# Attention scores of depth 64: even and odd heads in the two halves of the matmul array

## The chip, the cores and the metric

One core of a Trainium2 chip (trn2) runs the whole kernel. The metric is the device time of one execution in microseconds (us); the profile is one further execution, recorded instruction by instruction. TensorE (PE) does the matmuls, and loading their weights has a row of its own (PEld); VectorE is DVE, ScalarE is ACT, GpSimd is POOL, and SP issues most of the DMAs.

## The reference, cut to what matters

The layer has 16 sequences of 512 tokens of width 128, with 16 heads of 8 channels each:

```
qkv = x @ w_qkv                        # [16, 512, 3*128]
scores = q @ k.T / sqrt(8)             # for each sequence and head: 512 x 512
attn = softmax(scores) @ v             # [16, 16 heads, 512, 8]
x = layernorm(x + attn @ w_out)
x = layernorm(x + moe(x))              # 8 experts, top 2, capacity 320, with a fallback
```

The change touches the attention alone. The kernel computes the scores with operands in bf16, but to the accuracy of fp32: q and k are each split into three bf16 parts, and all 3 x 3 products of parts of the 8 channels are summed, which makes the depth of a score matmul 72. The softmax subtracts a row's maximum; it stays the same function when that maximum is slightly off.

## The kernel before

**Passes and units.** Each of the 16 sequences is a pass `b`. A pass has 16 units `u`; unit u does four heads (group g = u // 4) for one tile of 128 keys (t = u % 4). The passes 0, 1, 14 and 15 are written out, and the others run in a hardware loop of two passes a turn.

**Two matmuls a score.** Each score is computed twice. First `score_max` (L349) writes a tile of 128 queries x 512 keys of one head into one of three banks of `max_ps`; DVE takes the maximum of each row (`maximum`, L565). Twelve heads later the maxima, negated, transposed and split into three bf16 parts, stand as three more rows below the 72 rows of q, against rows of ones below k. `score_exp` (L364) then multiplies 75 rows, transposed (128 keys x 512 queries), into one of three banks of `exp_ps`, and ACT takes the exponential (`exps`, L444) into `probs`. A unit has four matmuls of each kind, written E0 to E3 and M0 to M3 here. A bank is written again only when it has been read: E(n) waits for the exponential of E(n-3), M(n) for the maximum of M(n-3) (`before_bank`). So E3 of a unit waits for the first exponential of the same unit.

**The order on PE.** PE takes its instructions in the order in which they are written. A unit is E0 M0 E1 E2 M1 E3 M2 M3 (`ORDER`), then at most one task, then `pv` of the unit before (L375: for each of the four heads, fp32, probs against v with a column of ones, in the four column quarters of the array). The tasks (`AT`) are: transposes of x (unit 1), the normalisation of a group of heads (2, 9, 11, 14), the transpose of the attention's output (3), the maxima's transpose (4 and 12), projections q, k, v (5, 7, 10) and the output projection (6). Units 0, 8, 13 and 15 have none. In units 1, 5, 9 and 13 ACT copies the finished `pv_ps` between its second and third exponential (`e_raw`, L497), and pv waits for that copy.

**The stacks.** `parts_to_dram` writes the bf16 parts to DRAM, and `stack_load` (L190) reads them back as q_stack and k_stack, 72 rows x 16 heads x 512, in two halves of eight heads with one DMA each. `rows` (L198) puts the three rows of maxima below q with three DMAs a half, each a single row of 8 KB. All of these are on SP's queue, in an order written out by hand. `LEAD = 12`: a unit computes the maxima of the head that is 12 heads ahead. In pass 15 there is no next sequence, so its units 4 to 15 have no maxima.

## Time and profile before

| | |
|---|---|
| median of 3 runs | 1180.23 us (1176.9 to 1180.76) |
| the profiled execution | 1184.51 us, span 1182.8 us |
| its mean granted TensorE clock | 0.965 |
| the prologue, up to the first E0 | 62.12 us |
| the 16 passes, first E0 to first E0 of unit 15 of pass 15 | 62.12 to 902.35 us |
| PE, DVE, ACT busy over the span | 91%, 74%, 64% |

The span runs from the first to the last instruction of the profiled execution. Its own time is 1.7 us above its span and 4.3 us above the median, so a change of the span is added to either. A busy share says how much of the time an engine had an instruction running; matmuls overlap their neighbours, so PE's is not a measure of how full the array is.

### The profile page before, as it was taken

The page shows a single profiled execution, that of the slowest core. Times are in us where ns is not written, and L with a number is a line of the kernel's source. Part 1 is how long each engine was busy: PE and PEld are TensorE (multiplying, and loading weights), DVE is VectorE, ACT ScalarE, POOL GpSimd, SP SyncE. Part 2 cuts the span into 40 slices and gives each one's busy share as a digit, 9 for nine tenths or more (in the row PEclk, how much of TensorE's full clock was granted, in tenths as well). Part 3 has the DMA queues.
Part 4 walks back from the last instruction along what each step waited for, and adds up shares of the span by engine and source line. Part 5 has one row for each costly group of instructions (what it writes and reads, how often), then busy time and mean ns, then how long its engine had stood idle before and what let it go on. Part 6 is the DMA issues. An engine that isn't in the chain of part 4 may idle for free. (4 is left out here: it accounts for less than half of the span.)

```text
span 1182.8 us, 21523 instructions
## 1 busy us (share of the span) xinstructions
PE 1071.7 (91%) x6008; PEld 459.5 (39%) x6008; DVE 878.4 (74%) x1853; ACT 756.3 (64%) x1471; POOL 262.4 (22%) x225
## 2 busy tenths in 40 slices
PE   4899999999999999999999999999996997679970
PEld 1123333333333333343333334333322565567650
DVE  4878788887888787888888788888842569983116
ACT  2057778776877778687877878777775653124324
POOL 3101102020202012020202102020000013768655
PEclk9999999998999999999999999999998899889995
DMA  4704251433324151523424251432000830023246
GB/s 134 224 20 136 74 149 56 128 104 78 120 60 137 43 163 57 139 84 96 122 59 135 78 145 51 129 101 71 11 2 0 249 116 1 1 65 90 26 86 216
DMA packets 91672, 110.96 MB, mean 94 GB/s; under 512 B 10321, under 2 KB 80209, under 8 KB 86993
## 3 DMA queue, kind: packets, MB, share of 16 engines
q1 hardware_dynamic: 86608, 103.36, 30.7%
q0 software_dynamic: 4992, 6.82, 3.0%
q8 instruction: 25, 0.41, 0.1%
q14 instruction: 47, 0.38, 0.1%
HBM read 57.53 MB, written 51.84 MB: 92 GB/s over the span
## 5 line engine op out<-in xcount | busy, mean ns | idle before, releaser
L565 DVE TENSOR_REDUCE neg_max<-max_ps 128x1 f32<-128x512 f32 x1024 | 656.5, 682 | 157.8 <-PE max_ps L349 157.6
L444 ACT ACTIVATE probs<-exp_ps 128x512 f32<-128x512 f32 x1024 | 542.7, 604 | 204.4 <-PE exp_ps L364 193.4
L349 PE MATMUL max_ps<-k_stack,q_stack 72*128 72x512 bf16 x1024 | 362.7, 394 | 5.9 <-DMA k_stack<-qk_rows 5.1
L364 PE MATMUL exp_ps<-q_stack,k_stack 75*128 75x512 bf16 x1024 | 352.2, 386 | 10.2 <-ACT probs L444 10.2
L375 PE MATMUL pv_ps<-probs,v_ones 128*32 128x512 f32 x2048 | 275.5, 610 | 4.6 <-ACT out_raw L497 2.9
L364 PEld LDWEIGHTS exp_ps<-q_stack,k_stack 75*128 75x128 bf16 x1024 | 99.2, 98 | 372.7 <-ACT probs L444 287.3
L243 POOL TENSOR_TENSOR rest<-whole,part 128x512 f32<-128x512 f32 x32 | 36.9, 1153 | 580.0 <-ACT whole L459 580.0
L349 PEld LDWEIGHTS max_ps<-k_stack,q_stack 72*128 72x128 bf16 x1024 | 99.7, 97 | 96.1 <-DVE neg_max L565 30.9
L1135 ACT ACTIVATE hidden<-h_ps,fb_sb 128x512 f32<-128x512 f32 x64 | 43.7, 688 | 45.5 <-PE h_ps L981 45.5
L375 PEld LDWEIGHTS pv_ps<-probs,v_ones 128*32 128x32 f32 x2048 | 40.6, 108 | 79.1 <-ACT probs L444 32.6
L981 PE MATMUL h_ps<-x1T,fw_sb 128*128 128x512 f32 x128 | 66.6, 650 | 0.7 <-ACT x1T L1116 0.7
L995 PE MATMUL y_ps<-fw_sb,hidden 128*128 128x128 f32 x512 | 63.3, 281 | 1.5 <-ACT y_fb L1140 1.5
L995 PEld LDWEIGHTS y_ps<-fw_sb,hidden 128*128 128x128 f32 x512 | 61.6, 197 | 7.1 <-issue 6.2
L248 POOL TENSOR_TENSOR part<-rest,part 128x512 bf16<-128x512 f32 x32 | 36.9, 1156 | 83.1 <-ACT part L466 83.1
L258 POOL TENSOR_TENSOR z_stage<-z,attn_out 128x512 f32<-128x512 f32 x16 | 20.3, 1267 | 117.3 <-ACT attn_out L489 117.3
L1140 ACT COPY y_fb<-y_ps 128x512 f32<-128x512 f32 x16 | 9.4, 585 | 57.7 <-PE y_ps L995 57.7
L300 PE MATMUL misc_ps<-xT,w_qkv 128*128 128x512 f32 x64 | 36.9, 660 | 7.7 <-ACTq L461 6.3
L916 POOL DMA_INDIRECT sum_rows<-gathered,to_row x24 | 36.8, 1534 | 19.4 <-DMA sum_rows<-gathered,to_row 10.9
L928 POOL TENSOR_TENSOR gatheredT<-gatheredT,parts 128x1152 bf16<-128x1152 bf16 x8 | 33.4, 4179 | 28.2 <-DVE gatheredT L1331 28.2
L322 PE MATMUL misc_ps<-ident,out_raw 128*128 128x128 f32 x256 | 38.5, 272 | 0.7 <-ACT out_raw L497 0.7
L497 ACT COPY out_raw<-pv_ps 128x512 f32<-128x512 f32 x64 | 37.9, 592 | 1.2 <-PE pv_ps L375 1.2
L897 POOL TENSOR_TENSOR y_fb<-y_fb,fb_sb 128x512 f32<-128x512 f32 (+1 forms) x16 | 25.4, 1661 | 56.3 <-ACT y_fb L1140 56.3
(163 smaller groups left out, 844.8 us busy)
## 6 DMA issues: line engine op xcount, KB each, us to landing
qk_rows<-part SPq DMA_DIRECT2D x96, 384.0 KB, 3.9
q_stack<-qk_rows SPq DMA_DIRECT2D x32, 576.0 KB
k_stack<-qk_rows SPq DMA_DIRECT2D x32, 576.0 KB
x_stage<-in_L_attn_x POOLq DMA_DIRECT2D x16, 256.0 KB, 4.3
z<-in_L_attn_x SPq DMA_DIRECT2D x16, 256.0 KB, 8.3
x_rows<-z SPq DMA_DIRECT2D x16, 256.0 KB, 2.4
sum_rows<-z SPq DMA_DIRECT2D x16, 256.0 KB, 2.8
z<-sum_rows SPq DMA_DIRECT2D x16, 256.0 KB, 5.9
```

What stands on the lines that cost most here:

```text
L243: nc.gpsimd.tensor_tensor(rest[qk][:, :], whole[qk][:, :], part[qk][:, 0, :], ALU.subtract).then_inc(rest_done, 1)
L248: nc.gpsimd.tensor_tensor(part[qk][:, 2, :], rest[qk][:, :], part[qk][:, 1, :], ALU.subtract).then_inc(parts_done, 1)
L322: last = nc.tensor.transpose(misc_ps[:, t * P:(t + 1) * P], out_raw[g % 2][:, t * P:(t + 1) * P], ident[:, :])
L349: nc.tensor.matmul(max_ps[:, n % BANKS, :], q_stack[c][0:QK_ROWS, h, t * P:(t + 1) * P], k_stack[c][0:QK_ROWS, h, :], start=True, stop=Tru ...
L364: nc.tensor.matmul(exp_ps[:, n % BANKS, :], k_stack[c][0:ROWS, h, t * P:(t + 1) * P], q_stack[c][0:ROWS, h, :], start=True, stop=True).the ...
L375: mm = nc.tensor.matmul(pv_ps[VW * j:VW * (j + 1), :], v_ones[v_slot][:, t, g * GROUP + j, :], probs[u % 2][:, j, :], start=(t == 0), stop ...
L444: nc.scalar.activation(probs[u % 2][:, j, :], exp_ps[:, n % BANKS, :], ACT.Exp, scale=SCALE).then_inc(exp_done, 1)
L497: nc.scalar.copy(out_raw[g % 2][:, :], pv_ps[:, :]).then_inc(raw_done, 1)
L565: nc.vector.tensor_reduce(neg_max[h // HALF][:, h % HALF, t:t + 1], max_ps[:, (ST * h + t) % BANKS, :], AX.X, ALU.max, negate=True).then_i ...
L981: nc.tensor.matmul(h_ps[:, f, :], fw1[:, f * P:(f + 1) * P], x1T[:, k, :], start=True, stop=True).then_inc(h_wr, 1)
L995: mm = nc.tensor.matmul(y_ps[:, t * P:(t + 1) * P], hidden[place(k) % 2][:, f, t * P:(t + 1) * P], fw2[:, f, :], start=(f == 0), stop=(f = ...
L1135: nc.scalar.activation(hidden[at % 2][:, f, 0:width], h_ps[:, f, 0:width], ACT.Gelu, bias=bias[:, f:f + 1]).then_inc(h_rd, 1)
```

## The change

The 72 rows of a score are cut into a main part of 64 rows and a tail of 8. The main parts of an even head stand in partitions 0 to 63 and those of the odd head after it in 64 to 127 (`q_main`, `k_main`: a column for each pair of heads). The tails stand likewise, at partitions 0 and 64, with the three rows of maxima below them (`q_tail`, `k_tail`, filled once with zeros and ones). The matmul for the maximum takes the main part alone, 64 rows. The one for the exponential is two, into the same bank: main (64 rows, `score_exp`) and tail (64 rows, of which 11 count, `score_tail`). So a unit has 12 score matmuls in place of 8, all of 64 rows, in the order E0 M0 T0 E1 M1 T1 E2 M2 T2 E3 M3 T3. The half of the array alternates: E0 in the lower, M0 in the upper, T0 in the lower, E1 in the upper, and so on. ACT waits for the tail.

Loads: each half of a stack comes in with 8 DMAs instead of 2 (q and k, even and odd, main and tail), and the rows of maxima with 6 instead of 3. The heads are permuted on the host, so that the even heads of a half lie side by side. Two units now share a pair of heads for the maxima: four tiles of each.

```diff
@@ -18,8 +18,11 @@
 SCALE = 1.0 / float(D) ** 0.5
 PARTS = 3
 QK_ROWS = PARTS * PARTS * D
-ROWS = QK_ROWS + PARTS
+RG = P // 2
+TAIL = QK_ROWS - RG
+PAIRS = H // 2
 HALF = H // 2
+HP = PAIRS // 2
 GROUP = 4
 NG = H // GROUP
 VW = 32
@@ -55,10 +58,12 @@
     part = [sb(f"part{i}", [P, PARTS, S], BF16) for i in range(2)]
     whole = [sb(f"whole{i}", [P, S], F32) for i in range(2)]
     rest = [sb(f"rest{i}", [P, S], F32) for i in range(2)]
-    q_stack = [sb(f"q_stack{i}", [P, H, S], BF16) for i in range(2)]
-    k_stack = [sb(f"k_stack{i}", [P, H, S], BF16) for i in range(2)]
+    q_main = [sb(f"q_main{i}", [P, PAIRS, S], BF16) for i in range(2)]
+    k_main = [sb(f"k_main{i}", [P, PAIRS, S], BF16) for i in range(2)]
+    q_tail = [sb(f"q_tail{i}", [P, PAIRS, S], BF16) for i in range(2)]
+    k_tail = [sb(f"k_tail{i}", [P, PAIRS, S], BF16) for i in range(2)]
     v_ones = [sb(f"v_ones{i}", [P, ST, H, VW], F32) for i in range(2)]
-    neg_max = [sb(f"neg_max{i}", [P, HALF, ST], F32) for i in range(2)]
+    neg_max = [sb(f"neg_max{i}", [P, 2, HP, ST], F32) for i in range(2)]
     max_part = [sb(f"max_part{i}", [HALF * ST, PARTS, P], BF16) for i in range(2)]
     max_rest = [sb(f"max_rest{i}", [HALF * ST, 2, P], F32) for i in range(2)]
     probs = [sb(f"probs{i}", [P, GROUP, S], F32) for i in range(2)]
@@ -124,13 +129,19 @@
     RAW_AFTER = {0: 0, 1: AT["norm3"] + 1, 2: AT["norm0"] + 1, 3: 0}
     PRO = 8
 
-    def head_for_maxima(b, c, u, known):
+    def maxima_for(b, c, u, known):
 
         if u < H - LEAD:
-            return b, c, u + LEAD
+            return b, c, (u + LEAD) // 2
         if known is None or known < BATCH - 1:
-            return b + 1, 1 - c, u - (H - LEAD)
+            return b + 1, 1 - c, (u - (H - LEAD)) // 2
         return None
+
+    def rows_of(parity):
+        return slice(RG * parity, RG * parity + RG)
+
+    def parity_of(slot):
+        return FIRST if slot == 0 else 1 - FIRST
 
     def before_bank(n):
@@ -185,22 +196,27 @@
         def stack_load(b, c, half):
 
             sp.wait_ge(parts_out, 32 * PARTS * (b + 1))
-            hs = slice(half * HALF, (half + 1) * HALF)
-            for qk, stack in enumerate((q_stack[c], k_stack[c])):
-                sp.dma_start(stack[0:QK_ROWS, hs, :].rearrange("p h s -> p (h s)"),
-                             rows_dram[c, qk].rearrange("n m d h s -> (n m d) (h s)")[:, hs.start * S:hs.stop * S]
-                             ).then_inc(stack_in[c][half], 16)
+            for qk, (main, tail) in enumerate(((q_main[c], q_tail[c]), (k_main[c], k_tail[c]))):
+                src = rows_dram[c, qk].rearrange("n m d h s -> (n m d) h s")
+                for parity in range(2):
+                    hs = slice(half * HALF + parity * HP, half * HALF + (parity + 1) * HP)
+                    ps_ = slice(half * HP, (half + 1) * HP)
+                    sp.dma_start(main[rows_of(parity), ps_, :], src[0:RG, hs, :]).then_inc(stack_in[c][half], 16)
+                    sp.dma_start(tail[RG * parity:RG * parity + TAIL, ps_, :], src[RG:QK_ROWS, hs, :]
+                                 ).then_inc(stack_in[c][half], 16)
 
         def rows(b, c, half):
 
             sp.wait_ge(mpart3, 2 * b + half + 1)
-            for n in range(PARTS):
-                sp.dma_start(q_stack[c][QK_ROWS + n:QK_ROWS + n + 1, half * HALF:(half + 1) * HALF, :],
-                               max_part[half][:, n, :]).then_inc(mrow_in[half], 16)
+            for parity in range(2):
+                for n in range(PARTS):
+                    row = RG * parity + TAIL + n
+                    sp.dma_start(q_tail[c][row:row + 1, half * HP:(half + 1) * HP, :],
+                                 max_part[half][HP * ST * parity:HP * ST * (parity + 1), n, :]).then_inc(mrow_in[half], 16)
 
         for b in (0, 1):
             parts_to_dram(b, b)
-            sp.wait_ge(k_ones_set, b + 1)
+            sp.wait_ge(tails_set, 2 * b + 2)
             stack_load(b, b, 0)
             stack_load(b, b, 1)
         rows(0, 0, 0)
@@ -337,32 +353,37 @@
                                         start=True, stop=True)
             last.then_inc(misc_wr, 1)
 
-        def score_max(b, c, h, tiles=range(ST)):
-
-            if h % HALF == 0 and 0 in tiles:
-                pe.wait_ge(stack_in[c][h // HALF], 16 * (b - c) + 32)
-            for t in tiles:
-
-                n = ST * h + t
-                if not isinstance(b, int) or b > 0 or n >= BANKS:
-                    pe.wait_ge(max_done, TILES_B * b + before_bank(n))
-                nc.tensor.matmul(max_ps[:, n % BANKS, :], q_stack[c][0:QK_ROWS, h, t * P:(t + 1) * P],
-                                 k_stack[c][0:QK_ROWS, h, :], start=True, stop=True).then_inc(scores_a, 1)
-
-        def score_exp(b, c, u, heads):
+        def stacks_ready(b, c, half):
+
+            pe.wait_ge(stack_in[c][half], 64 * (b - c) + 128)
+
+        def score_max(b, c, pair, t, slot):
+
+            n = 2 * (ST * pair + t) + slot
+            if not isinstance(b, int) or b > 0 or n >= BANKS:
+                pe.wait_ge(max_done, TILES_B * b + before_bank(n))
+            rows = rows_of(parity_of(slot))
+            nc.tensor.matmul(max_ps[:, n % BANKS, :], q_main[c][rows, pair, t * P:(t + 1) * P],
+                             k_main[c][rows, pair, :], start=True, stop=True).then_inc(scores_a, 1)
+
+        def score_exp(b, c, u, j):
 
             g, t = u // ST, u % ST
-            if u % (UNITS // 2) == 0 and 0 in heads:
-
-                pe.wait_ge(mrow_in[u // (UNITS // 2)], 48 * b + 48)
-            for j in heads:
-                h = g * GROUP + j
-
-                n = GROUP * u + j
-                if not isinstance(b, int) or b > 0 or n >= BANKS:
-                    pe.wait_ge(exp_done, TILES_B * b + before_bank(n))
-                nc.tensor.matmul(exp_ps[:, n % BANKS, :], k_stack[c][0:ROWS, h, t * P:(t + 1) * P],
-                                 q_stack[c][0:ROWS, h, :], start=True, stop=True).then_inc(scores_b, 1)
+            n = GROUP * u + j
+            if not isinstance(b, int) or b > 0 or n >= BANKS:
+                pe.wait_ge(exp_done, TILES_B * b + before_bank(n))
+            nc.tensor.matmul(exp_ps[:, n % BANKS, :], k_main[c][rows_of(j % 2), 2 * g + j // 2, t * P:(t + 1) * P],
+                             q_main[c][rows_of(j % 2), 2 * g + j // 2, :], start=True, stop=False)
+
+        def score_tail(b, c, u, j):
+
+            g, t = u // ST, u % ST
+            n = GROUP * u + j
+            if u % (UNITS // 2) == 0 and j == 0:
+
+                pe.wait_ge(mrow_in[u // (UNITS // 2)], 96 * b + 96)
+            nc.tensor.matmul(exp_ps[:, n % BANKS, :], k_tail[c][rows_of(j % 2), 2 * g + j // 2, t * P:(t + 1) * P],
+                             q_tail[c][rows_of(j % 2), 2 * g + j // 2, :], start=False, stop=True).then_inc(scores_b, 1)
 
         def pv(b, v_slot, u):
@@ -384,19 +405,31 @@
             t_qk(b, b, n + 2, 1)
             if b == 0:
                 t_v(b, b, n + 3)
-        for h in range(LEAD):
-            score_max(0, 0, h)
-            if h == HALF:
+        for pair in range(LEAD // 2):
+            if pair % HP == 0:
+                stacks_ready(0, 0, pair // HP)
+            for t in range(ST):
+                for slot in range(2):
+                    score_max(0, 0, pair, t, slot)
+            if pair == HP:
                 t_max(0, 0, PRO - 1)
 
         def body(b, c, known):
             for u in range(UNITS):
 
-                ahead = head_for_maxima(b, c, u, known)
-                for tiles, heads in ORDER:
-                    score_exp(b, c, u, heads)
+                ahead = maxima_for(b, c, u, known)
+                if ahead is not None and ahead[2] % HP == 0 and u % 2 == 0:
+                    stacks_ready(ahead[0], ahead[1], ahead[2] // HP)
+                for i in range(GROUP // 2):
+                    t = u % 2 * 2 + i
+                    score_exp(b, c, u, 2 * i)
                     if ahead is not None:
-                        score_max(*ahead, tiles)
+                        score_max(*ahead, t, 0)
+                    score_tail(b, c, u, 2 * i)
+                    score_exp(b, c, u, 2 * i + 1)
+                    if ahead is not None:
+                        score_max(*ahead, t, 1)
+                    score_tail(b, c, u, 2 * i + 1)
                 count = tasks_before(b, known, u)
                 task = TASK.get(u)
                 if task is not None and has(task, known):
@@ -557,13 +590,14 @@
 
     @block.vector
     def _(dve):
-        def maximum(b, h, t):
-            dve.wait_ge(scores_a, 64 * b + 4 * h + t + 1)
-
-            if h % HALF == 0 and t == 0 and (not isinstance(b, int) or b >= 1):
-                dve.wait_ge(mpart1, 2 * b - 1 + h // HALF)
-            nc.vector.tensor_reduce(neg_max[h // HALF][:, h % HALF, t:t + 1], max_ps[:, (ST * h + t) % BANKS, :], AX.X, ALU.max,
-                                    negate=True).then_inc(max_done, 1)
+        def maximum(b, pair, t, slot):
+            n = 2 * (ST * pair + t) + slot
+            dve.wait_ge(scores_a, TILES_B * b + n + 1)
+
+            if pair % HP == 0 and t == 0 and slot == 0 and (not isinstance(b, int) or b >= 1):
+                dve.wait_ge(mpart1, 2 * b - 1 + pair // HP)
+            nc.vector.tensor_reduce(neg_max[pair // HP][:, parity_of(slot), pair % HP, t:t + 1], max_ps[:, n % BANKS, :],
+                                    AX.X, ALU.max, negate=True).then_inc(max_done, 1)
 
 
         def max_rest1(b, half):
@@ -611,13 +645,14 @@
                                     ALU.add).then_inc(moments_kept, 1)
 
         for b in (0, 1):
-            nc.vector.memset(k_stack[b][64:P, :, :], 1.0).then_inc(k_ones_set, 1)
+            nc.vector.memset(q_tail[b][:, :, :], 0.0).then_inc(tails_set, 1)
+            nc.vector.memset(k_tail[b][:, :, :], 1.0).then_inc(tails_set, 1)
         nc.vector.memset(eps_col[:, :, 0:1], 0.0)
         nc.vector.memset(eps_col[:, :, 1:2], EPS)
-        for h in range(LEAD):
-            for t in range(ST):
-                maximum(0, h, t)
-            if h == HALF:
+        for pair in range(LEAD // 2):
+            for n in range(2 * ST):
+                maximum(0, pair, n // 2, n % 2)
+            if pair == HP:
                 max_rest1(0, 0)
                 max_part2(0, 0, PRO - 1)
                 max_part3(0, 0)
@@ -1441,7 +1476,8 @@
     arrays["b2"] = np.ascontiguousarray(inputs["L0_ffn_b2"])
 
     w_qkv = np.asarray(inputs["L0_attn_w_qkv"]).reshape(E, 3, H, D)
-    arrays["L0_attn_w_qkv"] = np.concatenate([w_qkv[:, 0:2].swapaxes(2, 3).reshape(E, 2 * E),
+    by_parity = np.arange(H).reshape(2, HP, 2).swapaxes(1, 2).reshape(H)
+    arrays["L0_attn_w_qkv"] = np.concatenate([w_qkv[:, 0:2][:, :, by_parity].swapaxes(2, 3).reshape(E, 2 * E),
                                               w_qkv[:, 2].reshape(E, E)], axis=1)
 
     arrays["ident"] = np.eye(P, dtype=np.float32)
```

Line 31, `ORDER`, goes as well, and `max_done`, `mrow_in` and `stack_in` are counted accordingly (96 for 48, 128 for 32). What is left out of the diff are these counts on ACT, the views of `neg_max` in its new shape, and the same order on DVE in the loop.

## Rows read from the trace of the kernel before

**Rows 1.** The page, costliest groups: busy us, mean ns | idle before them, its releaser.

```profile
L444 ACT ACTIVATE probs<-exp_ps 128x512 f32<-128x512 f32 x1024 | 542.7, 604 | 204.4 <-PE exp_ps L364 193.4
...
L364 PEld LDWEIGHTS exp_ps<-q_stack,k_stack 75*128 75x128 bf16 x1024 | 99.2, 98 | 372.7 <-ACT probs L444 287.3
```

**Rows 2.** Windows: us; busy us (count) of PE, PEld, DVE, ACT, POOL; PEclk; DMA share, GB/s.

```profile
491.00:543.00 52.00, 50.28 (x295) 19.19 (x291) 42.02 (x84) 38.87 (x78) 7.78 (x7) 1.00 0.36 101
871.00:904.00 33.00, 27.63 (x165) 8.14 (x165) 3.88 (x19) 25.96 (x52) 2.54 (x2) 1.00 0.01 1
278.00:285.00 7.00, 7.00 (x29) 2.21 (x28) 3.78 (x6) 3.84 (x8) 0.00 (x0) 0.51 0.44 99
```

**Rows 3.** Timeline (start, duration, engine, line, operation): unit 8 of pass 8, no task.

```profile
519.62 0.39 PE L364 MATMUL exp_ps<-q_stack,k_stack 75*128 75x512 bf16 x1
...
519.85 0.38 PE L349 MATMUL max_ps<-k_stack,q_stack 72*128 72x512 bf16 x1
...
520.05 0.60 ACT L444 ACTIVATE probs<-exp_ps 128x512 f32<-128x512 f32 x1 [0.65 <-PE exp_ps L364]
...
520.72 0.38 PE L364 MATMUL exp_ps<-q_stack,k_stack 75*128 75x512 bf16 x1
...
520.94 0.59 PE L349 MATMUL max_ps<-k_stack,q_stack 72*128 72x512 bf16 x2
...
521.47 1.06 PE L375 MATMUL pv_ps<-probs,v_ones 128*32 128x512 f32 x8
...
522.46 0.39 PE L364 MATMUL exp_ps<-q_stack,k_stack 75*128 75x512 bf16 x1
```

**Rows 4.** Timeline, unit 7 of pass 15, without a task and without maxima.

```profile
880.34 0.82 PE L364 MATMUL exp_ps<-q_stack,k_stack 75*128 75x512 bf16 x3
880.83 2.07 ACT L444 ACTIVATE probs<-exp_ps 128x512 f32<-128x512 f32 x4 [0.79 <-PE exp_ps L364]
...
881.48 0.39 PE L364 MATMUL exp_ps<-q_stack,k_stack 75*128 75x512 bf16 x1 [0.32 <-ACT probs L444]
...
881.80 1.06 PE L375 MATMUL pv_ps<-probs,v_ones 128*32 128x512 f32 x8
...
882.80 0.82 PE L364 MATMUL exp_ps<-q_stack,k_stack 75*128 75x512 bf16 x3
```

**Rows 5.** Timeline, unit 9 of pass 8, whose task is four transposes.

```profile
523.78 0.59 PE L349 MATMUL max_ps<-k_stack,q_stack 72*128 72x512 bf16 x2
...
524.21 0.60 PE L322 MATMUL misc_ps<-ident,out_raw 128*128 128x128 f32 x4
...
524.74 1.06 PE L375 MATMUL pv_ps<-probs,v_ones 128*32 128x512 f32 x8
...
525.74 0.39 PE L364 MATMUL exp_ps<-q_stack,k_stack 75*128 75x512 bf16 x1
```

**Rows 6.** Timeline, unit 13 of pass 8, where pv waits for ACT's copy.

```profile
535.71 0.39 PE L364 MATMUL exp_ps<-q_stack,k_stack 75*128 75x512 bf16 x1
...
537.10 0.59 ACT L497 COPY out_raw<-pv_ps 128x512 f32<-128x512 f32 x1
...
537.75 1.07 PE L375 MATMUL pv_ps<-probs,v_ones 128*32 128x512 f32 x8
...
538.75 0.39 PE L364 MATMUL exp_ps<-q_stack,k_stack 75*128 75x512 bf16 x1
```

**Rows 7.** Timeline, end of pass 9: SP's issues, and the next pass's first score.

```profile
590.09 1.78 SPq L198 DMA_DIRECT2D q_stack<-max_part  x3
...
595.71 0.30 SPq L190 DMA_DIRECT2D q_stack<-qk_rows  x1
...
596.94 0.39 PE L364 MATMUL exp_ps<-q_stack,k_stack 75*128 75x512 bf16 x1
```

**Rows 8.** DMA issues of the maxima's rows: KB each, us from issue to landing.

```profile
q_stack<-max_part SPq DMA_DIRECT2D x96, 8.0 KB, 2.1
```

More of the change, by code:

```diff
@@ L30 @@
 TILES_B = H * ST
-ORDER = (((0,), (0,)), ((1,), (1, 2)), ((2, 3), (3,)))
+FIRST = 1
 UNITS = NG * ST
@@ L83, in attention @@
     load_z = [sem("load_z0"), sem("load_z1")]
-    k_ones_set = sem("k_ones_set")
+    tails_set = sem("tails_set")
     v_ones_set = sem("v_ones_set")
@@ L313, in t_max @@
             misc_turn(count)
-            nc.tensor.transpose(misc_ps[0:HALF * ST, 0:P], neg_max[half][:, :, :].rearrange("p h t -> p (h t)"),
+            nc.tensor.transpose(misc_ps[0:HALF * ST, 0:P], neg_max[half][:, :, :, :].rearrange("p a q t -> p (a q t)"),
                                 ident[:, :]).then_inc(misc_wr, 1)
@@ L476, in e_max @@
             if not isinstance(b, int) or b >= 1:
-                act.wait_ge(mrow_in[half], 48 * b)
+                act.wait_ge(mrow_in[half], 96 * b)
             nc.scalar.copy(max_part[half][:, 0, :], misc_ps[0:HALF * ST, 0:P]).then_inc(mpart1, 1)
@@ L634, in body @@
                     dve.wait_ge(stats_done, b)
-                ahead = head_for_maxima(b, c, u, known)
+                ahead = maxima_for(b, c, u, known)
                 for t in range(ST):
                     if ahead is not None:
-                        maximum(ahead[0], ahead[2], t)
+                        maximum(ahead[0], ahead[2], u % 2 * 2 + t // 2, t % 2)
                     if before.startswith("norm") and t == 0:
```

## The prediction

> **What bounds the kernel now.** I read the page's groups first, then the windows, then single units in the timeline. ACT's exponentials wait for PE most of their idle time, 193 us of it [rows 1]. In a whole pass PE is busy 50.3 of 52.0 us, DVE 42.0, ACT 38.9, at the full 2.4 GHz level of the clock (the first of [rows 2]). That looks like a kernel bound by PE's throughput, and then fewer columns through the array would pay at once. The units say otherwise, and the reader should look at two of them side by side.
>
> A unit without a task [rows 3] takes 522.46 - 519.62 = 2.84 us. E0 starts at 0, M0 at 0.23, so one score matmul takes a slot of about 0.22. ACT begins the first exponential at 0.43; E3 starts at 1.10, which is 0.67 after it; M2 follows at 1.32, M3 at 1.53 (two in 0.59, one alone 0.38), pv at 1.85, the next E0 at 2.84. Five slots before E3 make 1.10: throughput alone would put E3 there. But E3 also has to wait for the first exponential, which frees its bank. Which of the two holds?
>
> Pass 15 answers [rows 4]. Its unit 7 has no maxima: PE issues E0, E1, E2 and has nothing more to do, yet E3 starts 1.14 after E0, released by ACT. So there is a loop that doesn't depend on how full the array is: E0 to the first exponential 0.49, from there to E3 0.65, E3 to pv 0.32, pv to the next E0 1.00, in all 2.46. In a full unit the five matmuls just fill the 1.10 that this loop leaves empty; both limits fall on the same spot. After E3 a full unit adds M2 and M3, two slots, to the 2.46 (0.43, less 0.06 for a quicker start of the exponential).
>
> **The change part by part.**
>
> *Eight matmuls become twelve in two halves.* No row shows two row halves at work together, so I bound it. If they overlap fully, 12 matmuls take 6 slots, 1.3 us for 1.73. If not, 12 slots, 2.6 us. What speaks for overlap is the nearest row, pv: four heads in the four column quarters, eight records of fp32 in 1.06 us [rows 3], fewer than five slots of 0.22 for 8 x 512 columns. I take overlap. Weight loads (0.098 each [rows 1]) are 12 x 0.098 = 1.18 per unit and fit below 6 slots; if the tail's load could not be hidden, T0 and T3 come 0.10 later each, 0.20 a unit.
>
> *The loop gets two tails.* ACT now waits for T0, not E0. T0 uses the same half as E0, so it starts a slot later, 0.22. ACT starts at 0.22 + 0.43 = 0.65, and E3, now tenth in PE's order instead of sixth, is released at 0.65 + 0.67 = 1.32, where throughput would have had it at 0.88. Behind the waiting E3 stand M3, T3, the task and pv. T3 needs E3's half, so it starts at 1.54; pv 0.32 later at 1.86, the next E0 0.99 after that at 2.85. Against 2.84: a unit without a task gains nothing from a third less array time (+0.01). What was PE's work turns into PE's wait for ACT.
>
> *Ten more changes of the array's shape a pass.* From the last score matmul to pv, which runs in quarters, takes 0.32 [rows 3]; to the four transposes, which use the whole array as the scores did, 524.21 - 523.99 = 0.22 [rows 5]. So going to another shape costs 0.10 beyond the slot. Now the scores run in halves, and the ten tasks in the whole array (units 1 to 3, 5 to 7, 9 to 11, 14) pay it too; the maxima's transpose (4, 12), 32 columns wide, I count as paying it already. The unit of rows 5 becomes 1.54 + 0.32 + 0.53 + 1.00 = 3.39, from 3.28: +0.11. Bounds: free, and 0.20 if the pass through the array is dearer from halves (twice the row's value).
>
> The row is of whole to quarters; none is of halves to whole. The Trainium skill, TensorEngine Tiling (Array Packing), section Tiling Modes, says that any change of the tiling mode drains TensorE. By that rule the ten tasks pay, as I have it; if only quarters drained, they would pay nothing, 15 us less over the kernel. The trace agrees as far as it goes, 0.32 against 0.22.
>
> *Unit 13* has no task, and pv waits there for ACT's copy, from 537.10 to 537.69 [rows 6]. The copy stands behind two exponentials, which come 0.22 later: +0.22.
>
> *A pass:* 10 x 0.11 + 0.22 + 5 x 0.01 = 1.37. Fifteen passes: 20.6. Pass 0 lacks three tasks (units 2, 3, 6), -0.3; pass 14 lacks those of units 1, 5 and 7, of which the first two are then held by the copy, +0.1: 20.4.
>
> *Pass 15.* Its units 0 to 3 add 0.01, 0.22, 0.11 and 0.11, 0.5. In units 4 to 15 there are no maxima to fill in, so both tails are pure loss: 2.46 + 0.44 = 2.90. Six such units (4, 7, 8, 10, 12, 15) +0.44 each, 2.6; units 6, 11, 14 with a task +0.54 each, 1.6; unit 9, with task and copy, +0.24; units 5 and 13, held by the copy, +0.22 each. Together 5.1.
>
> *At nothing:* DVE still has four reductions a unit, hidden as now by PE (42.0 of 52.0 us busy [rows 2]); M0 even comes a little earlier, and if DVE were late by over 0.2 in a unit, M3 would be next to wait. The fills of the tails: four of half the length for two. SP: per half, 6 rows of maxima instead of 3 at 0.59 an issue, so 590.09 + 3.6 + 2.1 to land = 595.8 [rows 7, 8], against T0 of the next pass at 597.2: hidden, with 1.4 us to spare where there were 3.0. The load of a stack, 8 issues of about 0.30 instead of 2, is needed twelve units later; the z load behind it slips 1.8 us and is read by POOL later in the pass. If the rows of maxima lost their cover, T0 would wait, twice a pass, and E1 with it.
>
> *Sum:* 20.4 + 0.5 + 5.1 = +26 us. The profiled execution's 1184.5 becomes 1210.5; it lies 4.3 above the median, so on the scale of the medians 1180.2 + 26 = 1206. With these shape changes free, 15 less (150 tasks x 0.10): 1191. With them at 0.20, 1221. With unhidden weight loads, 0.20 in 256 units, 51 more on the path: 1257, the outer end.
>
> **The rivals.**
>
> 1. *A quicker matmul (faster).* A matmul of 512 columns takes 0.38 to 0.39 [rows 3], of which 0.22 is the slot; the other 0.17 is the way through the array. If that way is half as long in a half array, T0 reaches ACT 0.085 sooner, and the wait of pv behind T3 shrinks by half its 0.10. That is 0.13 in each of some 240 units, 31 against the 26: 1175. It decides from 0.10 a unit upwards. For it: depth is all that changes in the operation. Against: rows 4 and 3 differ in depth by three only, so nothing measures it.
>
> 2. *Throughput sets the unit (faster).* Then 6 slots put the last pair at 1.10 instead of 1.53: 0.43 less in 244 units, plus 15 for the shapes: 1090. Against it stands rows 4: with only three matmuls ahead E3 still starts at 1.14. ACT or DVE would not stop it (38.9 and 42.0 of 52 [rows 2]). The Trainium skill speaks for it: TensorEngine Tiling (Array Packing), section Overview, gives up to twice the speed for a contraction of at most 64 rows. No row here shows that, and this kernel would get at most the 6 slots for 8.
>
> 3. *The halves don't overlap (slower).* T3 is the twelfth slot, at 2.42, pv at 2.74, the unit 3.73: +0.89 in 244 units, 217, and 15 for shapes and 5 for pass 15 on top: about 1417. In between lies any part of it.
>
> 4. *The clock falls.* From 278 to 285 us the clock is at 0.51 of full, the 1.2 GHz level (the third of [rows 2]); 7 us there do 3.5 us of work, a loss of 3.5. PE now waits 0.44 more in every unit, and may fall to that level oftener. Against it, units 4 to 15 of pass 15, with PE busy 27.6 of 33.0 us, ran at full clock throughout (the second of [rows 2]). Six more such stretches would be +21: 1227, inside the range; the lower level for the whole attention would be hundreds of us.
>
> 5. *No change.* Free changes of shape and a gain of 0.05 a unit would cancel: 1180.
>
> **How the numbers follow.** My forecast, between 1184 and 1257, has 0.62 (its own range); rival 1 has 0.09, rival 2 0.04, rival 3 0.12, the clock for the whole attention 0.03, no change 0.10. A measurement of this kernel can hardly tell 0.3%, 3.5 us, from no change. So faster 0.13, same 0.10, slower 0.77. The range takes in the forecast, no change and rival 1's value, 0.81 together: 1172 to 1257. The predicted time is 1206.
>
> **What the changed profile would show.** Two halves together: E0 and M0 start within some 0.1 of each other and T0 0.22 after E0; if rival 3, the twelve starts are 0.22 apart. The loop: PE idle ahead of E3, released by ACT, some 0.4 in every unit; the first exponential 0.65 after E0, 2.85 from E0 to E0. Shapes: 0.32 from T3 to the transposes, 3.39 a unit. Pass 15: 2.90 a unit. A first exponential under 0.57 after E0 speaks for rival 1; no wait ahead of E3, for rival 2. I am wrong if the halves overlap and a unit without a task falls well below 2.75, or if PE waits for something this loop doesn't hold: DVE's maxima, the rows of maxima or a clock at its lower level.

## The result, and the profile after

| | before | after |
|---|---|---|
| median | 1180.49 us (1176.9 to 1180.77, 4 runs) | 1218.16 us (1216.66 to 1220.66, 4 runs) |
| ratio, 95% interval | | 1.033 (1.030 to 1.036) |
| profiled execution, span | 1184.51, 1182.8 us | 1220.66, 1219.0 us |
| first E0 | 62.12 us | 62.40 us |
| E0 of unit 15 of pass 15 | 902.35 us | 938.58 us |

The kernel became 3.3% slower: 37.7 us in the medians, 36.2 in the span of the profiled executions, against a predicted 26. All of it lies between the first and the last unit of the attention. Cut at the E0 of each pass:

| us | predicted | measured |
|---|---|---|
| start | 0 | +0.3 |
| pass 0 | +1.1 | -1.8 |
| pass 1 | +1.4 | +2.0 |
| passes 2 to 13, their units | 12 x 1.37 = +16.4 | 12 x (53.82 - 52.04) = +21.4 |
| passes 2 to 13, extra at the jumps of the hardware loop | 0 | 19.5 - 12.2 = +7.3 |
| pass 14 | +1.5 | +1.9 |
| pass 15 | +5.6 | +5.2 |
| together | +26 | +36.3 |

The window of after that answers to the first of [rows 2] (the same columns):

```profile
491.00:543.00 52.00, 48.69 (x336) 16.06 (x333) 40.04 (x78) 38.02 (x76) 7.79 (x7) 1.00 0.35 84
```

In the loop passes PE is a little less busy than before (48.7 of 52.0 us for 50.3), though it has more instructions; DVE and ACT are less busy too. Nothing came closer to its limit.

The timeline of after, unit 8 of pass 8, which has no task, as in [rows 3]:

```profile
532.89 0.39 PE L375 MATMUL exp_ps<-q_main,k_main 64*128 64x512 bf16 x1
532.89 0.39 PE L366 MATMUL max_ps<-k_main,q_main 64*128 64x512 bf16 x1
...
533.11 0.38 PE L385 MATMUL exp_ps<-q_tail,k_tail 64*128 64x512 bf16 x1
...
533.12 0.38 PE L375 MATMUL exp_ps<-q_main,k_main 64*128 64x512 bf16 x1
...
533.53 0.60 ACT L477 ACTIVATE probs<-exp_ps 128x512 f32<-128x512 f32 x1 [0.82 <-PE exp_ps L385]
...
534.17 0.09 PEld L375 LDWEIGHTS exp_ps<-q_main,k_main 64*128 64x128 bf16 x1 [0.53 <-ACT probs L477]
534.18 0.39 PE L375 MATMUL exp_ps<-q_main,k_main 64*128 64x512 bf16 x1
534.28 0.09 PEld L366 LDWEIGHTS max_ps<-k_main,q_main 64*128 64x128 bf16 x1
534.29 0.38 PE L366 MATMUL max_ps<-k_main,q_main 64*128 64x512 bf16 x1
...
534.40 0.38 PE L385 MATMUL exp_ps<-q_tail,k_tail 64*128 64x512 bf16 x1
...
534.71 1.07 PE L396 MATMUL pv_ps<-probs,v_ones 128*32 128x512 f32 x8
...
535.71 0.39 PE L375 MATMUL exp_ps<-q_main,k_main 64*128 64x512 bf16 x1
```

E0 and M0 start together, and T0 and E1 together a slot of 0.22 later: the halves work at once. The first exponential starts 0.64 after E0, E3 at 1.29 after its wait for ACT (the load of its weights stands 0.53), T3 at 1.51, pv at 1.82, and the next E0 at 2.82. Against 2.84 before, a unit without a task is unchanged.

Unit 7 of pass 15, without task and maxima, as in [rows 4], takes 916.12 - 913.24 = 2.88, from 2.46:

```profile
913.24 0.39 PE L375 MATMUL exp_ps<-q_main,k_main 64*128 64x512 bf16 x2
...
914.59 0.39 PE L375 MATMUL exp_ps<-q_main,k_main 64*128 64x512 bf16 x1 [0.32 <-ACT probs L477]
...
916.12 0.39 PE L375 MATMUL exp_ps<-q_main,k_main 64*128 64x512 bf16 x2
```

Unit 11 of pass 8, with four transposes, as in [rows 5], from T3 on; and the middle of unit 5 of the same pass (its projection of q):

```profile
544.54 0.38 PE L385 MATMUL exp_ps<-q_tail,k_tail 64*128 64x512 bf16 x1
...
544.85 0.42 PEld L338 LDWEIGHTS misc_ps<-ident,out_raw 128*128 128x128 f32 x4 [0.33 <-issue]
544.85 0.66 PE L338 MATMUL misc_ps<-ident,out_raw 128*128 128x128 f32 x4
...
545.44 1.07 PE L396 MATMUL pv_ps<-probs,v_ones 128*32 128x512 f32 x8
```

```profile
522.74 0.38 PE L385 MATMUL exp_ps<-q_tail,k_tail 64*128 64x512 bf16 x1
523.04 0.30 PEld L316 LDWEIGHTS misc_ps<-xT,w_qkv 128*128 128x128 f32 x2 [0.33 <-issue]
523.04 1.12 PE L316 MATMUL misc_ps<-xT,w_qkv 128*128 128x512 f32 x2
524.10 1.06 PE L396 MATMUL pv_ps<-probs,v_ones 128*32 128x512 f32 x8
```

The same projection in before, unit 5 of pass 8:

```profile
510.03 0.41 PEld L300 LDWEIGHTS misc_ps<-xT,w_qkv 128*128 128x128 f32 x2
510.24 1.02 PE L300 MATMUL misc_ps<-xT,w_qkv 128*128 128x512 f32 x2
511.19 1.06 PE L375 MATMUL pv_ps<-probs,v_ones 128*32 128x512 f32 x8
```

From the last score matmul to the task are now 0.30 to 0.31, for 0.22 before. And one more thing has changed: the weight loads of the task start with its first matmul. In before they started ahead of it, 0.21 us ahead for the projection of q, and it took 0.95 from its first matmul to pv, now 524.10 - 523.04 = 1.06. The four transposes take 0.59 for 0.53. So a unit with transposes went from 3.28 to 3.41 (+0.13), those with projections of q and k from 3.70 to 3.88, of v and of the output from 3.73 to 3.91 (+0.18), and the two with the maxima's transpose from 2.95 to 3.04 (+0.09).

Unit 13, as in [rows 6], went from 3.04 to 552.73 - 549.47 = 3.25: ACT's copy and what hangs on it come 0.2 later.

```profile
549.47 0.39 PE L375 MATMUL exp_ps<-q_main,k_main 64*128 64x512 bf16 x1
...
551.08 0.59 ACT L530 COPY out_raw<-pv_ps 128x512 f32<-128x512 f32 x1
...
551.73 1.07 PE L396 MATMUL pv_ps<-probs,v_ones 128*32 128x512 f32 x8 [0.36 <-ACT out_raw L530]
...
552.73 0.39 PE L375 MATMUL exp_ps<-q_main,k_main 64*128 64x512 bf16 x1
```

In the page's groups T0 waits for the rows of maxima 0.7 us in the whole kernel; what answers to [rows 7] stayed hidden.

```profile
L385 PE MATMUL exp_ps<-q_tail,k_tail 64*128 64x512 bf16 x1024 | 347.7, 380 | 0.7 <-DMA q_tail<-max_part 0.7
```

What no row of before led me to look for is a jump of the hardware loop, here from pass 9 to 10:

```profile
615.55 0.09 PEld L375 LDWEIGHTS exp_ps<-q_main,k_main 64*128 64x128 bf16 x1 [3.62 <-issue]
615.55 0.38 PE L375 MATMUL exp_ps<-q_main,k_main 64*128 64x512 bf16 x1 [2.71 <-issue]
```

PE stands for 2.71 us and waits for nothing that the profile shows. By the view of waits this happens at all five jumps (13.6 us in all), and the page's part on DMA queues names what came meanwhile: the queue of instructions carries 73 packets, in before 25, and 44 of after's fall between 270 and 800 us, nine in each turn of the loop; in before none do. After four of the five jumps the clock is at half of full (the 1.2 GHz level) for 3.4 us:

```profile
PE exp_ps L375 <- issue: 13.6, 5, 3.0
```

```profile
q8 instruction: 73, 1.20, 0.4%
```

```profile
616.30:619.70 3.40, 3.40 (x17) 0.62 (x14) 2.29 (x4) 2.28 (x4) 0.00 (x0) 0.50 0.99 205
```

### The profile page after: what moved, and what is told of

Same layout as the page of the kernel before. It is cut to its first block and busy times, and to the rows that moved or that the text cites. A ratio compares the mean times of both kernels' runs of the same rounds, so it can differ in the third digit from the quotient of the medians.

```text
span 1219.0 us, 23854 instructions
## 1 busy us (share of the span) xinstructions
PE 1082.6 (89%) x7032; PEld 425.5 (35%) x7032; DVE 868.1 (71%) x1855; ACT 755.6 (62%) x1471; POOL 263.8 (22%) x225
## 5 line engine op out<-in xcount | busy, mean ns | idle before, releaser
L599 DVE TENSOR_REDUCE neg_max<-max_ps 128x1 f32<-128x512 f32 x1024 | 649.2, 681 | 200.1 <-PE max_ps L366 199.8
L375 PE MATMUL exp_ps<-q_main,k_main 64*128 64x512 bf16 x1024 | 353.0, 385 | 29.6 <-issue 13.6
L366 PE MATMUL max_ps<-k_main,q_main 64*128 64x512 bf16 x1024 | 367.5, 395 | 6.5 <-DMA k_tail<-qk_rows 5.3
L385 PE MATMUL exp_ps<-q_tail,k_tail 64*128 64x512 bf16 x1024 | 347.7, 380 | 0.7 <-DMA q_tail<-max_part 0.7
L375 PEld LDWEIGHTS exp_ps<-q_main,k_main 64*128 64x128 bf16 x1024 | 79.1, 94 | 403.6 <-ACT probs L477 331.5
L366 PEld LDWEIGHTS max_ps<-k_main,q_main 64*128 64x128 bf16 x1024 | 96.0, 94 | 59.7 <-DVE neg_max L599 23.0
L385 PEld LDWEIGHTS exp_ps<-q_tail,k_tail 64*128 64x128 bf16 x1024 | 95.8, 95 | 29.5 <-DMA q_tail<-max_part 1.2
L316 PE MATMUL misc_ps<-xT,w_qkv 128*128 128x512 f32 x64 | 39.8, 706 | 7.7 <-ACTq L494 6.3
L338 PE MATMUL misc_ps<-ident,out_raw 128*128 128x128 f32 x256 | 42.0, 286 | 0.7 <-ACT out_raw L530 0.7
L951 POOL DMA_INDIRECT sum_rows<-gathered,to_row x24 | 36.8, 1535 | 19.5 <-DMA sum_rows<-gathered,to_row 11.0
L622 DVE RECIPROCAL inv_den<-misc_ps 128x16 f32<-128x16 f32 x64 | 15.5, 242 | 34.3 <-PE misc_ps L338 34.3
```

The costliest lines, as they stand in the source:

```text
L316: nc.tensor.matmul(misc_ps[:, :], w_qkv[:, qk * E:(qk + 1) * E], xT[c][:, :], start=True, stop=True).then_inc(misc_wr, 1)
L338: last = nc.tensor.transpose(misc_ps[:, t * P:(t + 1) * P], out_raw[g % 2][:, t * P:(t + 1) * P], ident[:, :])
L366: nc.tensor.matmul(max_ps[:, n % BANKS, :], q_main[c][rows, pair, t * P:(t + 1) * P], k_main[c][rows, pair, :], start=True, stop=True).the ...
L375: nc.tensor.matmul(exp_ps[:, n % BANKS, :], k_main[c][rows_of(j % 2), 2 * g + j // 2, t * P:(t + 1) * P], q_main[c][rows_of(j % 2), 2 * g ...
L385: nc.tensor.matmul(exp_ps[:, n % BANKS, :], k_tail[c][rows_of(j % 2), 2 * g + j // 2, t * P:(t + 1) * P], q_tail[c][rows_of(j % 2), 2 * g ...
L599: nc.vector.tensor_reduce(neg_max[pair // HP][:, parity_of(slot), pair % HP, t:t + 1], max_ps[:, n % BANKS, :], AX.X, ALU.max, negate=True ...
```

## The experiments

**1. Without T0** (`t0_out`). After without the first tail of each unit; E0 releases ACT.

```diff
-            nc.tensor.matmul(exp_ps[:, n % BANKS, :], k_main[c][rows_of(j % 2), 2 * g + j // 2, t * P:(t + 1) * P],
+            mm = nc.tensor.matmul(exp_ps[:, n % BANKS, :], k_main[c][rows_of(j % 2), 2 * g + j // 2, t * P:(t + 1) * P],
-                             q_main[c][rows_of(j % 2), 2 * g + j // 2, :], start=True, stop=False)
+                             q_main[c][rows_of(j % 2), 2 * g + j // 2, :], start=True, stop=j == 0)
+            if j == 0:
+                mm.then_inc(scores_b, 1)
...
+            if j == 0:
+                return
             nc.tensor.matmul(exp_ps[:, n % BANKS, :], k_tail[c][rows_of(j % 2), 2 * g + j // 2, t * P:(t + 1) * P],
```

> The changed kernel without the tail matmul of the first head of a unit (T0); E0 releases ACT itself. Leaves out the 8 tail rows and the maxima for every fourth head. Theory (the loop E0, T0, first exponential, E3, T3, pv): T0 stands in the loop, so the first exponential starts 0.43 after E0 instead of 0.64, E3 1.08 instead of 1.29, and a unit without a task takes 2.60 to 2.62 us instead of 2.82; 0.21 in 256 units is 54 us, about 1164. Rival (the time is that of twelve matmuls in the array): one of twelve less is at most half a slot, 0.11 a unit, 28 us, about 1190, and the same as when T1 is left out.

Measured: 1154.91 us, 0.977 of before (0.974 to 0.980). The timeline of its unit 8 of pass 8:

```profile
502.85 0.39 PE L375 MATMUL exp_ps<-q_main,k_main 64*128 64x512 bf16 x1
...
503.28 0.60 ACT L481 ACTIVATE probs<-exp_ps 128x512 f32<-128x512 f32 x1 [0.61 <-PE exp_ps L375]
...
503.93 0.39 PE L375 MATMUL exp_ps<-q_main,k_main 64*128 64x512 bf16 x1
...
505.46 0.39 PE L375 MATMUL exp_ps<-q_main,k_main 64*128 64x512 bf16 x1
```

ACT starts at 0.43 instead of 0.64, E3 at 1.08 instead of 1.29, and the unit takes 2.61 instead of 2.82: the slot that was taken out comes back whole. A loop pass falls from 53.82 to 50.63, and the jumps cost 9.3 us in all instead of 19.5, since this kernel's PE code no longer has to be loaded anew (next run).

**2. Without T1** (`t1_out`). The same edit with `j == 1`: as much less work for the array, but of a tail that isn't in the loop from E0 to ACT and back.

```diff
-                             q_main[c][rows_of(j % 2), 2 * g + j // 2, :], start=True, stop=False)
+                             q_main[c][rows_of(j % 2), 2 * g + j // 2, :], start=True, stop=j == 1)
+            if j == 1:
+                mm.then_inc(scores_b, 1)
...
+            if j == 1:
+                return
```

> The changed kernel without the tail matmul of the second head of a unit (T1); as much work left out as without T0, but not in the loop. Theory: no change, 1216 to 1220, a unit without a task 2.82. Rival (the time is that of the matmuls in the array): the same gain as without T0, about 1190.

Measured: 1205.91 us, 1.020 of before (1.017 to 1.024). Every unit of the loop is the same as in after to 0.01 us, and a pass takes 53.82 as well: PE's throughput is not the limit. But the kernel is 12 us quicker than after, and I had no term for that. It all comes from the jumps, which cost 6.5 us instead of 19.5. The timeline at the jump to pass 8, and the clock over five jumps:

```profile
497.62 0.39 PE L375 MATMUL exp_ps<-q_main,k_main 64*128 64x512 bf16 x1
...
499.61 1.58 ACT L481 ACTIVATE probs<-exp_ps 128x512 f32<-128x512 f32 x3 [2.11 <-PE exp_ps L389]
...
500.27 0.39 PE L375 MATMUL exp_ps<-q_main,k_main 64*128 64x512 bf16 x1 [1.37 <-ACT probs L481]
```

```profile
270.00:800.00 530.00, 514.12 (x3403) 170.91 (x3399) 421.00 (x841) 391.82 (x779) 73.97 (x67) 1.00 0.38 96
```

PE doesn't stand ahead of E0 any more; only ACT comes late at the jump, as it does in before, and the clock stays at full. Between 270 and 800 us the queue of instructions carries nothing. A pass of the loop in after has 732 records of matmuls and weight loads on PE, so a turn of two passes has 1464; this kernel has 64 fewer. Somewhere between the two the loop's body ceases to stay loaded.

**3. The shape alone** (`half_shape`). Before, with its eight score matmuls and its order, but with two of the nine products left out, so that 56 and 59 rows all stand in the lower half of the array. Nothing works side by side; only the shape changes.

```diff
-QK_ROWS = PARTS * PARTS * D
+QK_ROWS = PARTS * PARTS * D - 2 * D
...
-                             rows_dram[c, qk].rearrange("n m d h s -> (n m d) (h s)")[:, hs.start * S:hs.stop * S]
+                             rows_dram[c, qk].rearrange("n m d h s -> (n m d) (h s)")[0:QK_ROWS, hs.start * S:hs.stop * S]
...
-            nc.vector.memset(k_stack[b][64:P, :, :], 1.0).then_inc(k_ones_set, 1)
+            nc.vector.memset(k_stack[b][32:64, :, :], 1.0).then_inc(k_ones_set, 1)
```

> The kernel before, with scores of 56 and 59 rows instead of 72 and 75 (the products of the third part of q with the second and third of k are left out), so that they run in the lower half of the array, all of them, in the order of before: the change of shape alone, nothing overlaps. Theory: a unit without a task stays at 2.84 (at most 0.03 less), four transposes cost 0.13 more, a projection 0.18 more, the maxima's transpose 0.09 more, 1.7 us a pass, about 1207. Rivals: if going from halves to the whole array is free, 1180; if a matmul of half depth reached ACT sooner, by 0.08, a unit would be shorter by that, 20 us, about 1160 to 1190.

Measured: 1217.52 us, 1.030 of before (1.026 to 1.033). The timeline of its unit 1 of pass 8:

```profile
516.55 0.59 PE L349 MATMUL max_ps<-k_stack,q_stack 56*128 56x512 bf16 x2
517.08 0.66 PE L295 MATMUL misc_ps<-ident,x_stage 128*128 128x128 f32 x4
517.66 1.07 PE L375 MATMUL pv_ps<-probs,v_ones 128*32 128x512 f32 x8
```

The last score matmul starts a slot after 516.55, so 0.31 pass from it to the transposes, and 0.58 from there to pv: the same numbers as in after. A unit without a task stays at 2.84; those with transposes rise by 0.14, with projections by 0.19 to 0.20, with the maxima's transpose by 0.10; unit 13 stays at 3.04. A loop pass takes 53.91 without the jumps, +1.87, and after's is +1.78. So the shape explains the loss of a pass whatever the order and the tails, unit 13 apart. The Trainium skill, TensorEngine Tiling (Array Packing), section Tiling Modes, says that a change of the tiling mode drains TensorE; the trace agrees in both kernels, 0.31 for 0.22, and halves to whole pay as quarters do. The time of the run as a whole says less. The jumps cost this kernel 18.8 us, for 12.2 in before, for it also spends 27 us of the loop in two stretches at the half level of the clock (10.2 us in before); the longer one in the windows:

```profile
283.60:303.80 20.20, 20.20 (x68) 5.80 (x60) 9.16 (x16) 8.57 (x16) 0.00 (x0) 0.50 0.10 19
```

Both follow a jump of the loop. Why they last longer here than in the other kernels, no run tells. Nor is it settled what they cost the median: two of the four executions had a mean clock of 0.972 and 0.975 over the whole run, for 0.961 in the profiled one, and were hardly quicker (1214.54 and 1217.68 us, for 1217.37).

**4. Halves without tails** (`no_tail`). The change with the same two products left out: 56 and 59 rows fit into one half, so a unit has eight score matmuls in pairs.

```diff
-TAIL = QK_ROWS - RG
+DEEP = QK_ROWS - 2 * D
+ROWS = DEEP + PARTS
...
-                             q_main[c][rows_of(j % 2), 2 * g + j // 2, :], start=True, stop=False)
-
-        def score_tail(b, c, u, j):
...
+                             q_main[c][rows_of(j % 2), 2 * g + j // 2, :], start=True, stop=True).then_inc(scores_b, 1)
```

> The changed kernel without any tail: main parts of 56 rows (7 of the 9 products; the third part of q with the second and third of k is left out) and the three rows of maxima right below them, 59 rows, in the two halves as before. Eight score matmuls a unit again, two at a time. Theory: the loop is the short one of pass 15 before the change, E3 1.09 after E0, pv 1.40, a unit without a task 2.40 to 2.45; the units with tasks 2.99 to 3.5; a pass 46.4 instead of 53.8, about 1095 to 1105. If DVE's four reductions (2.4 to 2.5 a unit, more with its other work) are late next, up to 2 us more a pass, 1125. Rival (the halves themselves cost more than they give): not below before, 1180.

Measured: 1142.29 us, 0.967 of before (0.964 to 0.969), short of what I expected. The timeline of its unit 8 of pass 8:

```profile
493.34 0.39 PE L374 MATMUL exp_ps<-q_main,k_main 59*128 59x512 bf16 x1
...
494.41 0.09 PEld L374 LDWEIGHTS exp_ps<-q_main,k_main 59*128 59x128 bf16 x1 [0.74 <-ACT probs L464]
494.42 0.39 PE L374 MATMUL exp_ps<-q_main,k_main 59*128 59x512 bf16 x1 [0.25 <-ACT probs L464]
494.54 0.09 PEld L363 LDWEIGHTS max_ps<-k_main,q_main 56*128 56x128 bf16 x1
494.55 0.39 PE L363 MATMUL max_ps<-k_main,q_main 56*128 56x512 bf16 x1
...
494.86 0.16 PEld L385 LDWEIGHTS pv_ps<-probs,v_ones 128*32 128x32 f32 x8 [0.23 <-issue]
```

E3 starts at 1.08, as the loop says. M3 is in the other half and could start with it, but comes at 1.21, and pv waits for M3: 2.52 a unit where I expected 2.40 to 2.45. A loop pass takes 49.8 where I expected 46.4; the lateness of M3 is at most some 2 us of that, unit 13 still takes 3.04 behind ACT's copy, and the rest I have not traced. Whether it is DVE, whose maximum frees M3's bank, or the load of M3's weights, the next kernel tells.

**5. No tails, maxima over half the keys** (`no_tail_half_max`). The fourth kernel with DVE's maxima taken over 256 of the 512 keys.

```diff
-            nc.vector.tensor_reduce(neg_max[pair // HP][:, parity_of(slot), pair % HP, t:t + 1], max_ps[:, n % BANKS, :],
+            nc.vector.tensor_reduce(neg_max[pair // HP][:, parity_of(slot), pair % HP, t:t + 1], max_ps[:, n % BANKS, 0:S // 2],
```

> The version without tails, its maxima taken over the first 256 of the 512 keys alone, so that DVE's reduction is about half as long; leaves out half of the maximum. Theory: in it M3 is the late one (1.21 after E0, behind the first maximum, while E3 starts at 1.08); with a shorter reduction M3 comes right behind E3, pv at 1.40, a unit without a task 2.40 to 2.42 instead of 2.52, four transposes 3.00 instead of 3.11: 0.11 in 240 units, 26 us, about 1116. Rival (DVE is not on the path): 1142.

Measured: 1119.55 us, 0.949 of before (0.946 to 0.952). The total came out near the expectation, but not in the way that I had it: about half of the gain over the fourth kernel is the prologue, where DVE's first maxima stand alone (first E0 at 54.3 instead of 61.9), and pass 0 (3.6 us less). A loop pass gained 0.7, and its units without a task little, 2.52 to 2.50. The timeline of unit 8 of pass 8:

```profile
476.35 0.09 PEld L374 LDWEIGHTS exp_ps<-q_main,k_main 59*128 59x128 bf16 x1 [0.74 <-ACT probs L464]
...
476.46 0.09 PEld L363 LDWEIGHTS max_ps<-k_main,q_main 56*128 56x128 bf16 x1
```

With DVE out of the way M3 still starts 0.11 behind E3: its weight load starts 0.11 after E3's, which waited for ACT. The same 0.10 stands in after (534.17 and 534.28), where T3 in E3's half covers it. It belongs to the passes of the hardware loop. In unit 8 of pass 1, which is written out, the two loads start together behind the same wait for ACT, and the unit takes 2.45 (2.52 in the fourth kernel):

```profile
127.05 0.09 PEld L374 LDWEIGHTS exp_ps<-q_main,k_main 59*128 59x128 bf16 x1 [0.80 <-ACT probs L464]
127.05 0.09 PEld L363 LDWEIGHTS max_ps<-k_main,q_main 56*128 56x128 bf16 x1
```

So DVE was the late one in the fourth kernel, as I had it, but in the loop something else stands 0.02 behind it. There the trace has a register operation of PE (0.06 us, at the line of M3's wait, whose value depends on the loop's counter) as E3's load starts, and none where the pass is written out; no run takes it away by itself.

**6. Four passes a turn** (`after_turn4`, `before_turn4`). The same edit on both kernels: two jumps instead of five, and twice the code in the loop.

```diff
-        with engine.Fori(1, BATCH // 2 - 1) as i:
-            for c in (0, 1):
-                body(2 * i + c, c, None)
+        with engine.Fori(0, (BATCH - 4) // 4) as i:
+            for k in range(4):
+                body(4 * i + 2 + k, k % 2, None)
```

> The changed kernel with four passes instead of two in a turn of the hardware loop, so that it jumps back twice instead of five times. The five jumps cost it 19.5 us over ordinary units (PE stands still for up to 2.7 us for want of instructions, and runs at half clock for some 3.4 us after), against 12.1 us in the kernel before; without T1 they cost 6.5. Theory (the jump is what costs): three of five saved, 12 us, about 1206. Rival (the longer body makes each jump dearer, or code loading holds PE up elsewhere): 1218 or more.

Measured: 1209.36 us, 1.025 of before (1.022 to 1.028). The units are after's; the two jumps cost 9.3 us for 19.5, and PE stands for its code twice, 5.4 us in all by the view of waits.

> The kernel before, with four passes in a turn. Its trace shows no code being loaded between 270 and 815 us: PE's two passes stay where they are; those of the changed kernel are loaded again all the time. Theory (each jump costs, whatever the length): three of five saved, 12.1 x 3/5 = 7 us, about 1174. Rival (the four passes don't stay, and each jump then waits for code as in the changed kernel, 3.9 us): two jumps at 3.9, 8 us instead of 12, 1177; code loads all through its trace.

Measured: 1191.52 us, 1.010 of before (1.007 to 1.014). Fewer jumps made this kernel slower, by 1.0%. The body has become too long to stay loaded (the queue of instructions carries 59 packets instead of 25), and each of the two jumps is followed by 13.4 us at half clock, so that they cost 21.4 us for 12.2 at five; the first in the windows:

```profile
382.00:395.40 13.40, 11.14 (x36) 3.12 (x35) 5.21 (x9) 5.28 (x10) 0.00 (x0) 0.50 0.17 41
```

The code load can thus be had in before without any of the change. Here the Trainium skill, Runtime: NRT & Kernel Launch, section Instruction fetch mechanics, bears on it: code comes in blocks of 16 KiB, and a taken branch to code that is not held stops the engine until it is fetched. The trace agrees, 1.20 MB in 73 packets (16.4 KB each) and 2.71 us at the jump of after. The same section of the Trainium skill says that crossing a block in sequence is mostly hidden. The trace agrees: between the jumps after's units equal those of the second run, whose loop loads nothing, to 0.01 us.

**7. No tails, the copy first** (`no_tail_raw`). The fourth kernel, with ACT's copy of `pv_ps` ahead of the second exponential instead of the third.

```diff
-                exps(b, u, (1,))
-                if has("q", known) and u == AT["q"] + 2:
-                    e_part2(b + 2, 0)
                 if u % ST == 1 and u > 1:
...
+                exps(b, u, (1,))
+                if has("q", known) and u == AT["q"] + 2:
+                    e_part2(b + 2, 0)
                 exps(b, u, (2, 3))
```

> The version without tails, with ACT's copy of the finished pv_ps ahead of its second exponential instead of behind it. Theory: unit 13 waits for the copy alone (pv at 2.04), so it falls from 3.04 to 2.55; the other three units with a copy have tasks that take as long; 0.5 us a pass, 8 us, about 1134. Rival: the exponentials behind the copy come 0.5 later and hold up the next unit, 1142 or more.

Measured: 1135.5 us, 0.962 of before (0.959 to 0.966). Unit 13 falls from 3.04 to 2.64, but unit 14 rises from 3.11 to 3.31, as ACT is now late there; a loop pass gains 0.2, passes 14 and 15 1.4 and 1.6. It beats before and after, at the price of two of the nine products.

## Why the prediction came out as it did

**The overlap of the halves: right.** E0 and M0 start together, a pair follows every 0.22, and T0's weight load is hidden. The Trainium skill, TensorEngine Tiling (Array Packing), section Overview, gives up to twice the speed; the trace agrees for the array, two matmuls a slot, and the unit has none of it. Six slots for eight are a quarter less array time; the third that the prediction names is a slip.

**The loop with two tails: right, to 0.03.** Predicted 0.65, 1.32, 1.54, 1.86 and 2.85 for the first exponential, E3, T3, pv and the next E0; measured 0.64, 1.29, 1.51, 1.82 and 2.82. Without T0 the unit loses a slot, without T1 nothing, which no theory of throughput allows. Rival 2 falls with that, rival 3 with the overlap, and rival 1 with the time from T0 to ACT: 0.42 in after, for 0.43 from E0 to ACT in before.

**Changes of shape: the right mechanism, the size too small.** This is the term that was mis-sized. "+0.11" for each of ten tasks measured +0.13 for six of them and +0.18 for four. I had priced the move between shapes alone, and left out that the task's weights can then no longer be loaded ahead. And the maxima's transpose, "which I count as paying it already", had not paid: +0.09 twice a pass. Together a pass lost 1.78 instead of 1.37, 5.0 us over the loop. The third run shows it without overlap or tails.

**Unit 13: right,** +0.21 for +0.22. **Pass 15: right,** 2.88 a unit for 2.90, 5.2 us for 5.6, of which 0.44 was for unit 15, behind the last cut. Unit 4, counted as one without a task, still has the maxima's transpose (2.57 to 3.10). **At nothing: right** for SP, the stacks and the rows of maxima (0.7 us).

**The jumps: not foreseen, 7.3 us.** The count of PE's instructions was in the prediction only as work for the array. It is also code: 64 matmuls and 64 weight loads more a pass, and the turn no longer stays loaded. The second run, with 64 records fewer a turn, has none of the loss, and the first run has hardly any.

**The clock (rival 4): in small parts.** Inside the units, where PE waits 0.4 for ACT every time, the level never fell. In the loop it was at half for 13.6 us, all after jumps, for 10.2 in before: 1.7 us more are lost. Pass 0 went the other way: its unit 1 took 3.76 us for 6.27, as the full level came back earlier (a slot is 0.43 up to 73 us in before, and 0.22 from 67 us on in after), and that is most of the 2.9 us by which pass 0 beat its term. Why it did, no run tells; but in the two kernels of the sixth experiment, whose pass 0 is the same code, pass 0 takes 54.4 us with the change and 54.5 without, so most of this gain belongs to the two executions compared here.

The 10.2 us between 26 and 36.2 are thus 5.0 for the shapes, 7.3 for the jumps and 0.8 for small terms, less 2.9 in pass 0, which I had not foreseen either: it was luck that the total came out no farther off. The mechanism that I forecast carries most of the loss, and the jumps come on top.

## What to carry to other kernels

Before packing matmuls into halves of the array, find the loop of waits that a unit goes round: here the tail stood in it and cost as much as the two slots saved, and the versions that gained had no tail between E0 and ACT, whether T0 alone was left out or the whole depth fitted one half; each of them leaves out a part of the scores. Count what each neighbour of the packed matmuls pays for the change of shape, its weight load that no longer runs ahead included. And count the instructions that a hardware loop's body gains, for code that no longer stays loaded is paid at every jump.

## What the runs showed of the hardware that I had not expected

Between a loop body of 1400 recorded instructions of PE (the second run) and one of 1464 (after), code began to be loaded anew in every turn, and PE stood 2.7 us at each jump. After a jump the clock fell to its lower level for 3.4 us in after, for up to 20 us in the third kernel, and not at all in the second. Behind the wait for ACT the weight loads of the two halves started together in the passes written out (127.05 in the fifth kernel), and 0.10 to 0.11 apart in those of the hardware loop, where a register operation of PE stands between them.
